# Audio tower with routed experts: expert tiles add to rows of the output in DRAM

### What does this kernel compute?

```python
h = tok(x)                                   # (64, 62, 192)
h = h + attn(_layernorm(h, axis=-1))
# ffn on x2 = _layernorm(h), flattened to 3968 tokens:
route_c = argmax(softmax(x2 @ Wsc + bsc))    # 4 common experts
dropped = _drop_mask(route_c, pmax_c, 992)   # tokens past an expert's capacity, weakest first
common  = ffn_c[route_c](x2) * scale_c       # gelu(x @ W1 + b1) @ W2 + b2, 192 -> 768 -> 192
unique  = ffn_u[route_u](x2) * scale_u       # 4 unique experts
out = h + common + dropped * unique
```

### Which lines change?

While the pairs run, SyncE stores each pair's tokens with their attention from `hb` straight to the output. `x2` and `xs_dram` get two more columns per row: the row of the output that the token belongs to (1 << 20 where there is none, beyond the bounds check) and its weight; VectorE copies them to `meta` with each tile. For every tile, GpSimd gathers the 128 rows of the output by `meta`, VectorE adds the weighted bias and then the weighted result, and GpSimd scatters the sums back to the same rows. The tile stores of SyncE, the gathers at the end and the additions at the end are gone. The 32 scatters of the unique rows are issued in fours beside common tiles 26 to 33, and the first read of a unique tile waits until all common tiles are stored.

```diff
-                             zrow.unsqueeze(1).to_broadcast([P, 2, C2])).then_inc(cleared, 16)
-            with sp.Fori(0, PAIRS - 1) as i:
+                             zrow.unsqueeze(1).to_broadcast([P, 2, ROW])).then_inc(cleared, 16)
+
+            def store_h2(j):
+                sp.wait_ge(dve_seq, h2_of(j + DEPTH))
+                for b in range(2):
+                    sp.dma_start(out_pairs[bass.ds(j, 1), b, :, :].rearrange("j t n -> (j t) n"),
+                                 hb[PAD6 * b:PAD6 * b + T6, :]).then_inc(h2_stored, 16)
+            with sp.Fori(0, DEPTH + 2) as i:
                 sp.wait_ge(xn_ready, i + 1)
                 load_pair(i + 1)
+            with sp.Fori(0, PAIRS - DEPTH - 3) as j:
+                store_h2(j)
+                sp.wait_ge(xn_ready, j + (DEPTH + 3))
+                load_pair(j + (DEPTH + 3))
+            for j in range(PAIRS - DEPTH - 3, PAIRS):
+                store_h2(j)
 
...
-            def steps(g, rows):
+            def steps(g):
 
                 for k in range(2):
-                    sp.wait_ge(xt_ps, 2 * g + (k + 1))
+                    sp.wait_ge(xt_sb, 2 * g + (k + 2))
                     load_tile((2 * g + 2 + k) * P, k)
-                    if rows[k]:
...
             sp.wait_ge(scattered[0], 16 * PAIRS)
             for k in range(2):
                 load_tile(k * P, k)
-            steps(0, (None, "common"))
-            with sp.Fori(0, half - 2) as g:
-                steps(g + 1, ("common", "common"))
+            with sp.Fori(0, half - 1) as g:
+                steps(g)
             sp.wait_ge(scattered[1], 16 * PAIRS)
-            steps(half - 1, ("common", "common"))
-            steps(half, ("common", "unique"))
-            with sp.Fori(0, UNIQUE // 2 - 2) as g:
-                steps(g + (half + 1), ("unique", "unique"))
-            for t in range(TILES - 3, TILES):
-                sp.wait_ge(y_sb, t + 3)
-                store_tile(t, t % 2, "unique")
-
-
-            for q in range(8):
-                sp.wait_ge(mixed_u, (q + 1) * 4)
-                for b in range(2):
-                    sp.dma_start(out[4 * q:4 * q + 4, b, :, :].rearrange("j t n -> t j n"),
-                                 h2[PAD6 * b:PAD6 * b + T6, place(4 * q):place(4 * q) + 4, :]).then_inc(stored, 16)
-            sp.wait_ge(stored, 16 * 16)
+            with sp.Fori(0, TILES // 2 - half) as g:
+                steps(g + (half - 1))
+            for k in range(2):
+                sp.wait_ge(row_stored[k], 16 * (TILES // 2))
 
...
 
-            pool_e.wait_ge(cleared, 16 * TILES // 2)
             offset = bass.IndirectOffsetOnAxis
-            for u in range(2):
-                pool_e.wait_ge(placed, u + 1)
-                for j in range(PAIRS):
-                    nc.gpsimd.indirect_dma_start(xs_dram, offset(ap=dest[:, u, j:j + 1], axis=0), x2[:, place(j), :],
-                                                 None).then_inc(scattered[u], 16)
-
-            pool_e.wait_ge(scattered[1], 16 * PAIRS)
+
+            def scatter(u, j):
+                nc.gpsimd.indirect_dma_start(xs_dram, offset(ap=dest[:, u, j:j + 1], axis=0), x2[:, place(j), :],
+                                             None).then_inc(scattered[u], 16)
+
+            def row_of(t):
+                return offset(ap=meta[:, 2 * t:2 * t + 1].bitcast(U32), axis=0)
+
+            def read_rows(t):
+
+                pool_e.wait_ge(xt_sb, t + 2)
+                pool_e.wait_ge(y_sb, t + 1)
+                nc.gpsimd.indirect_dma_start(h_tok[t % 2], None, out_rows, row_of(t), bounds_check=B * T6 - 1,
+                                             oob_is_err=False).then_inc(row_read[t % 2], 16)
+
+            def store_rows(t):
+                pool_e.wait_ge(y_sb, t + 3)
+                nc.gpsimd.indirect_dma_start(out_rows, row_of(t), y_tok[t % 2], None, bounds_check=B * T6 - 1,
+                                             oob_is_err=False).then_inc(row_stored[t % 2], 16)
+
+            pool_e.wait_ge(placed, 1)
+            for j in range(PAIRS):
+                scatter(0, j)
+            pool_e.wait_ge(h2_stored, 32 * (PAIRS + DEPTH + 1))
+            for t in range(COMMON):
+                read_rows(t)
+                if t >= 2:
+                    store_rows(t - 2)
+                if t >= COMMON - 8:
+                    if t == COMMON - 8:
+                        pool_e.wait_ge(placed, 2)
+                    for j in range(4):
+                        scatter(1, 4 * (t - COMMON + 8) + j)
+            for t in range(COMMON - 2, COMMON):
+                store_rows(t)
+
             for k in range(2):
-                pool_e.wait_ge(y_store[k], 16 * (COMMON // 2 + 1))
-            for j in range(PAIRS):
-                nc.gpsimd.indirect_dma_start(x2[:, place(j), :], None, yc_dram,
-                                             offset(ap=src[:, 0, j:j + 1], axis=0)).then_inc(gathered_c, 16)
-
-            for k in range(2):
-                pool_e.wait_ge(y_store[k], 16 * (TILES // 2 + 1))
-            for j in range(PAIRS):
-                nc.gpsimd.indirect_dma_start(yu[:, j, :], None, yu_dram,
-                                             offset(ap=src[:, 1, j:j + 1], axis=0)).then_inc(gathered_u[j // 8], 16)
+                pool_e.wait_ge(row_stored[k], 16 * len(range(k, COMMON, 2)))
+            for t in range(COMMON, TILES):
+                read_rows(t)
+                if t >= COMMON + 2:
+                    store_rows(t - 2)
+            for t in range(TILES - 2, TILES):
+                store_rows(t)
 
...
+
+            nc.vector.memset(spare(), 0.0).then_inc(h2_stored, 32 * (DEPTH + 1))
...
                 if k == 0:
+                    dve.wait_ge(h2_stored, i * 32 + 32)
                     link(nc.vector.tensor_tensor(hb[:], ps_a[:, 0:C2], projb_sb[:], ALU.add), base)
                     moments(hb[:], base)
                     return
...
                 elif k == 6:
-                    here = bass.ds((i % PAIRS if isinstance(i, int) else i) * C2, C2)
-                    nc.vector.tensor_tensor(h2_flat[:, here], ps_a[:, 0:C2], hp[:], ALU.add)
                     link(nc.vector.tensor_tensor(hb[:], ps_a[:, 0:C2], hp[:], ALU.add), base)
                     moments(hb[:], base)
...
-                    here = bass.ds((i % PAIRS if isinstance(i, int) else i) * C2, C2)
+                    here = bass.ds((i % PAIRS if isinstance(i, int) else i) * ROW, C2)
                     nc.vector.tensor_copy(x2_flat[:, here], xn[:, 0:C2])
...
             dve.wait_ge(cleared, 16 * TILES // 2)
+            nc.vector.tensor_copy(x2[:, :, C2].bitcast(I32), out_ids_sb[:].bitcast(I32))
             with dve.Fori(0, PAIRS - 2) as j:
                 body(j + 1)
...
-                then(nc.vector.tensor_copy(src[:, u, :], row(20)))
-
                 then(nc.vector.tensor_scalar(row(22), row(22), -1.0, 1.0, ALU.mult, ALU.add))
                 then(nc.vector.scalar_tensor_tensor(row(23), ids_sb[:], float(TRASH[u] - base * P), row(22), ALU.add, ALU.mult))
                 then(nc.vector.scalar_tensor_tensor(row(23), row(23), float(base * P), row(20), ALU.add, ALU.add))
                 then(nc.vector.tensor_copy(dest[:, u, :], row(23)))
-                nc.vector.memset(spare(), 0.0).then_inc(placed, 1)
+                if u == 1:
+                    dve.wait_ge(scattered[0], 16 * PAIRS)
+                nc.vector.tensor_copy(x2[:, DEPTH:PAIRS, C2 + 1], wm[:, u, 0:PAIRS - DEPTH])
+                nc.vector.tensor_copy(x2[:, 0:DEPTH, C2 + 1], wm[:, u, PAIRS - DEPTH:PAIRS]).then_inc(placed, 1)
...
-                nc.vector.memset(spare(), 0.0).then_inc(y_store[k], 16)
...
 
             def channel_major(t, k):
                 dve.wait_ge(xt_ps, t + 1)
+                nc.vector.tensor_copy(meta[:, bass.ds(2 * t, 2)], xt_tok[k][:, C2:ROW])
                 nc.vector.tensor_copy(xt_ch[k][:, 0, :], ps_v[:, 0:P])
                 nc.vector.tensor_copy(xt_ch[k][0:CB, 1, :], ps_v[0:CB, P:2 * P]).then_inc(xt_sb, 1)
 
             def expert_rows(t, k, turn):
                 e = dve.value_load(expert[0:1, bass.ds(t, 1)], min_val=0, max_val=2 * NE - 1)
+                weight = meta[:, bass.ds(2 * t + 1, 1)]
+                dve.wait_ge(row_read[k], 16 * turn + 16)
+                nc.vector.scalar_tensor_tensor(h_tok[k], b2_flat[:, bass.ds(e * C2, C2)], weight, h_tok[k],
+                                               ALU.mult, ALU.add).then_inc(row_sum, 1)
                 dve.wait_ge(down_ps, t + 1)
-                dve.wait_ge(y_store[k], 16 * turn + 16)
-                nc.vector.tensor_tensor(y_tok[k], out_banks[k][:, 0:C2], b2_flat[:, bass.ds(e * C2, C2)],
-                                        ALU.add).then_inc(y_sb, 1)
+                if not (isinstance(turn, int) and turn == 0):
+                    dve.wait_ge(row_stored[k], 16 * turn)
+                dve.wait_ge(row_sum, t + 1)
```

(87 more changed lines are left out.)

### Where does the old version spend its time?

One profiled execution on the slowest core, in us unless ns is written; L12 is line 12 of the kernel. 1 busy time (PEld: TensorE's weight loads), 2 busy tenths in 40 slices (PEclk: granted clock), 3 DMA queues, 4 the chain that ended last, 5 costly groups with the idle time before them and its releaser, 6 DMA issues.

```text
span 2695.5 us, 54720 instructions
## 1 busy us (share of the span) xinstructions
PE 2350.1 (87%) x16042; PEld 1352.8 (50%) x16043; DVE 1760.4 (65%) x4398; ACT 1393.0 (52%) x2437; POOL 180.0 (7%) x215
## 2 busy tenths in 40 slices
PE   3999999999999999999999999999998642999960
PEld 1444444444444444444444444444444432999960
DVE  2777777777777777777777777777776454653341
ACT  1556666666666666666656666666664210323310
POOL 2000000000000000000000000000000004042221
PEclk9999999999999999999999999999999755999985
DMA  4000000000000000000000000000000015122212
GB/s 145 6 6 5 5 5 5 6 8 5 5 5 5 5 5 5 5 5 5 5 5 7 7 5 5 5 5 5 5 0 1 1 47 158 38 77 67 65 50 65
DMA packets 59589, 57.92 MB, mean 21 GB/s; under 512 B 12536, under 2 KB 55384, under 8 KB 59424
## 3 DMA queue, kind: packets, MB, share of 16 engines
q1 hardware_dynamic: 53408, 44.86, 5.9%
q0 software_dynamic: 6144, 12.59, 1.6%
HBM read 35.88 MB, written 21.53 MB: 21 GB/s over the span
## 4 chain that ended last, share of the span: by engine, by line
PE 68%; DVE 17%; issue 6%; POOL 2%; ACT 2%; DVEq 1%; SPq 1%; DMA 0%; POOLq 0%; ACTq 0%
PE ps_y L1347 21%; PE ps_c L1347 12%; PE ps_v L1413 5%; PE ps_r L1424 5%; PE ps_c L1336 4%; DVE pool L984 3%; PE ps_r L1571 2%; PE ps_w L1300 2%; PE ps_c L1571 2%; PE ps_y L1561 2%; PE ps_w L1561 2%; PE ps_y L1562 2%; PE ps_w L1562 2%; DVE pool L963 2%; PE ps_w L1319 1%
## 5 line engine op out<-in xcount | busy, mean ns | idle before, releaser
L1347 PE MATMUL ps_y<-pool 128*128 128x500 f32 x1816 | 912.6, 605 | 7.8 <-DVE pool L963 5.7
L750 ACT ACTIVATE pool<-pool,aff_sb 128x500 f32<-128x500 f32 (+2 forms) x557 | 428.2, 769 | 222.4 <-DVE pool L984 221.3
L740 ACT ACTIVATE pool<-pool 128x500 f32<-128x500 f32 (+2 forms) x592 | 337.9, 571 | 379.5 <-DVE pool L971 258.5
L971 DVE TENSOR_TENSOR pool<-ps_y,pool 128x500 f32<-128x500 f32 x454 | 307.7, 678 | 222.3 <-PE ps_y L1347 131.6
L984 DVE TENSOR_TENSOR pool<-pool,ps_r 128x500 f32<-128x500 f32 (+2 forms) x592 | 359.4, 607 | 119.6 <-PE ps_r L1424 82.4
L1347 PE MATMUL ps_c<-pool 128*128 128x500 f32 (+2 forms) x1004 | 417.4, 521 | 17.3 <-ACT pool L734 15.0
L1347 PEld LDWEIGHTS ps_y<-pool 128*128 128x128 f32 x1816 | 299.6, 190 | 218.0 <-issue 170.8
L963 DVE TENSOR_TENSOR pool<-pool 128x500 f32<-128x500 f32 x454 | 286.4, 672 | 16.5 <-ACT pool L718 12.8
L1424 PEld LDWEIGHTS ps_r<-parts,select_sb 128*128 128x128 bf16 x2368 | 147.3, 98 | 294.6 <-issue 224.3
L1424 PE MATMUL ps_r<-parts,select_sb 128*128 128x125 bf16 (+2 forms) x2368 | 220.0, 214 | 35.3 <-DVE pool L984 24.7
L1347 PEld LDWEIGHTS ps_c<-pool 128*128 128x128 f32 x1004 | 171.5, 195 | 147.7 <-issue 82.5
(11 more groups left out here) (229 smaller groups left out, 3143.9 us busy)
## 6 DMA issues: line engine op xcount, KB each, us to landing
pool<-in_xt SPq DMA_DIRECT2D x480, 19.5 KB
xs_dram<-h SPq DMA_DIRECT2D x31, 192.0 KB, 2.9
pool<-xs_dram SPq DMA_DIRECT2D x62, 96.0 KB, 1.9
pool<-in_w SPq DMA_DIRECT2D x8, 576.0 KB
yc_dram<-pool SPq DMA_DIRECT2D x34, 96.0 KB
pool<-in_w SPq DMA_DIRECT2D x8, 384.0 KB
out_dram<-h SPq DMA_DIRECT2D x16, 186.0 KB
yu_dram<-pool SPq DMA_DIRECT2D x28, 96.0 KB
```

The costliest lines, as they stand in the source:

```text
L740: nc.scalar.activation(sq[:, k % 2, 0:n], ycp[:, k % YCOPIES, 0:n], ACT.Square).then_inc(sq_done, 1)
L750: nc.scalar.activation(dst, src, ACT.Identity if layer == 7 else ACT.Gelu, bias=aff_sb[:, 1, layer:layer + 1], scale=aff_sb[:, 0, layer:la ...
L971: nc.vector.tensor_tensor(ycp[:, k % YCOPIES, :], ps_y[:, 0 if first else 1, 0:N], shared, ALU.add).then_inc(added, 1)
L1347: return mm(wide(bank), w, rows, start=start, stop=stop)
```

### How long did it take before?

| what | value |
|---|---|
| time, median of 3 | 2695.48 us |
| the profiled execution's own time | 2697.31 us |
| span of its profile | 2695.5 us |
| mean granted TensorE clock | 0.946 of full |
| TensorE busy | 2350.1 us (87%) |
| VectorE busy | 1760.4 us (65%) |
| ScalarE busy | 1393.0 us (52%) |
| GpSimd busy | 180.0 us (7%) |

### What was expected?

TensorE was taken to set the pace in the expert tiles, 4.85 us per result, with everything after the last result on the path. Sum: 2695.5 - 87 + 27 + 4 + 3 = 2642 us, range 2620 to 2665 us.

### Did it help?

Change in run time: -1.7%.

The changed kernel took 2650.99 us, the median of four runs (2644.23 to 2654.0), against 2695.19 us before: a ratio of 0.9832, 95% interval 0.982 to 0.9844. That is 44.2 us less; 2642 us was forecast. The profiled execution is the fastest of the four: 2644.23 us, span 2642.4 us.

What follows compares the result with a forecast made beforehand.

Steps and rivals of the forecast that it cites:

- The tail: After the last expert result: 93 us of gathers, additions and output stores go, one scatter and the closing remain; 87 us gained.
- Ordinary tiles: Expert tiles: two GpSimd issues take 2.5 of 4.85 us, gathers land in time, VectorE's 0.36 us addition fits its 1.70 us wait.
- the feared landing of 10 us: Strongest opposing case: row gathers land after 10 us, not 3.7; 1.5 us more per tile, 2735 us; chance of slower 0.04.
- The bunched scatters: Tiles 26 to 33: six issues each, 61 us against 39 us, then last scatters hold tile 34; 27 us lost.
- the clock's return: After the gap in the expert tiles, the granted clock's return was estimated to cost 4 us.
- the wait between common and unique tiles: Between common and unique expert tiles: this wait, together with code now unrolled, was estimated to cost 3 us.
- Main loop: The token store added in the main loop was claimed to be off the path, with no term in the sum.

### Why the first tiles are slower

While VectorE searches for the dropped tokens between the results of tiles 1 to 15, it had little time to spare. Its waits from 2300 to 2345 us, first in the kernel before, then after (total, count, longest):

```profile
DVE pool L1203 <- issue: 3.6, 4, 0.9
DVE pool L1216 <- PE ps_c L1571: 2.7, 4, 0.7
...
DVE pool L1216 <- PE ps_r L1571: 2.0, 4, 0.5
```

```profile
DVE pool L1247 <- issue: 4.9, 8, 0.7
DVE pool L1233 <- PE ps_w L1583: 2.8, 3, 1.0
```

Before, the results (L1216) waited 0.5 to 0.7 us for TensorE. After, no result waits for TensorE, while the added operation (L1247) takes 0.42 us and has 0.6 us of the engine's own time ahead of it. The last run takes it away, with the wait for it:

```diff
-                nc.vector.scalar_tensor_tensor(h_tok[k], b2_flat[:, bass.ds(e * C2, C2)], weight, h_tok[k],
-                                               ALU.mult, ALU.add).then_inc(row_sum, 1)
...
-                dve.wait_ge(row_sum, t + 1)
```

> The changed kernel without the first of its two additions on VectorE per tile (the weighted bias onto the gathered rows), so the bias of the second expert layer is left out. Theory (while VectorE also runs the search for the dropped tokens, its added work is on the path): from the result of tile 0 to that of tile 15 the kernel takes 87 to 88 us, as before the change, and not the 91.3 us of the changed kernel; the later tiles keep 4.85 us. Rival (the gather of the rows is what slows these tiles): 91 us stay.

Measured in a single execution: 2644.81 us, span 2643.0 us. Tiles 0 to 15 take 88.09 us, against 87.09 us before the change and 91.29 us in the changed kernel (90.79 to 91.80 us in the three runs that keep the addition). Results wait for TensorE again, 0.7 to 0.9 us at most:

```profile
DVE pool L1250 <- PE ps_r L1589: 3.5, 5, 0.9
...
DVE pool L1250 <- PE ps_c L1589: 2.6, 4, 0.7
```

The gathers are still there, so it is VectorE's added work that costs 3.2 of these 4.2 us. The remaining 1.0 us was not taken apart.

No run was made for the 3.8 us more between first scatter and tile 0 (2.0 to 4.1 us in the other traces of this code), but the traces show where they go. TensorE starts on tile 0 at 2279.18 us before and at 2269.55 us after, and the granted clock returns from 0.50 to 1.00 later in the second. Two windows of the kernel before, then two of the kernel after:

```profile
2279.00:2286.00 7.00, 6.25 (x28) 5.57 (x28) 1.62 (x5) 0.78 (x2) 0.00 (x0) 0.53 0.07 21
2286.00:2292.00 6.00, 5.43 (x44) 5.42 (x44) 2.12 (x7) 2.47 (x4) 0.00 (x0) 1.00 0.07 20
```

```profile
2270.00:2284.00 14.00, 12.71 (x57) 12.01 (x56) 3.70 (x13) 2.61 (x5) 2.52 (x2) 0.50 0.11 30
2284.00:2286.00 2.00, 2.00 (x14) 2.00 (x14) 0.56 (x2) 0.63 (x1) 0.00 (x0) 0.93 0.19 50
```

Before, the clock is back 6.4 us after that start and the result of tile 0 comes 12.7 us after it; after the change it is 14.7 and 16.3 us. The other traces keep that order: 6.3 and 6.8 us with 12.7 and 12.9 us in the kernel before, and 8.0, 12.2, 14.5 and 14.8 us with 14.4, 15.4, 16.3 and 16.3 us in the changed code. Why the clock returns later there stays open.

### Why was the prediction right in its main part, and where it missed?

The main cause of the result: the stretch after the last expert tile falls from 93.6 us to 7.2 us (-86.4 us), and 35 us of that are given back in the middle of the expert tiles, where 32 scatters were put beside eight tiles. With a few smaller costs in the first tiles the median falls by 44.2 us, from 2695.19 to 2650.99 us; 53 us less were forecast, 2642 us.

**The tail: right, 87 us forecast, 86.4 us measured.** Storing tokens in the main loop and adding by tile leaves one scatter after the last result. The forecast took gathers, additions and output stores as one sum. The runs showed two chains side by side. Leaving out the last 32 gathers alone took 7.4 us off the kernel before; leaving out 14 of 16 output stores alone took 33 us off. That the forecast of this term came so near does not test how it was made up. The stores ran at 47 GB/s with a DMA share of 0.14, which is 2.2 of 16 engines, and 62 token rows were the outermost size of each. The Trainium skill, "DMA: Bandwidth & Descriptors", section "Why a DMA increments its semaphore by 16 and not by 1", says that a DMA uses the largest number of engines up to 16 that divides the slowest dimension of both of its access patterns; for 62 rows that is two. The trace agrees: 2 of 16 is 0.125, against the 0.14 measured. No run gave the stores another shape.

**Ordinary tiles: right from tile 16 on, wrong before.** Forecast was that gather and store fit GpSimd's time, that a gather lands in time, and that the added operation fits into the 1.70 us for which VectorE waits for TensorE before each result. Gathers landed in 2.7 us against 3.7 us assumed, so the feared landing of 10 us did not come, and the pace stayed at 4.85 us. But the 1.70 us was read at tiles 24 and 25. In tiles 1 to 15 VectorE also runs the search; in the first ten of them the wait was 0.5 to 0.7 us, and in two of the others there was none. The changed kernel took 4.2 us more from tile 0 to tile 15; without the added operation it took 1.0 us more. This step failed: a wait read in one stretch was used for the whole stage. Another 3.8 us, for which the forecast had no term, came before the result of tile 0, where the granted clock stayed at 0.50 for 14.7 us of TensorE's work instead of 6.4 us. Together this is 8 us, nearly the whole miss of 9 us.

**The bunched scatters: right in mechanism, and right in the sum by luck.** Forecast was that six issues a tile do not fit beside tiles 26 to 33 and that the last scatters then hold tile 34, 27 us in all; with 4 us for the clock's return, and 3 us for the wait between common and unique tiles and for unrolled code, 34 us. Tiles 25 to 37 took 35.2 us more (11.0 up to tile 31, 23.0 at tile 32, 1.2 after). But TensorE's second-layer product after its idle 25.14 us took 3.85 us instead of 2.12 us, which is 1.7 us for the clock, at 0.50 until then, where 4 us were allowed, and with all scatters of the unique rows left out, tiles 15 to 37 were at 0.4 us over their time before the change, so the wait between common and unique tiles costs under 1 us. The 35.2 us less these two leave 33 us where 27 us were forecast: counted from the gather of tile 26, TensorE began on tile 34 after 66.6 us (65 forecast), and tile 32 was done after 72.0 us (67 forecast), where the pace of 4.85 us would have had it at 37.9 us (40 forecast). Spread in twos over 16 tiles, the same scatters gave 2629.9 us; in fours four tiles earlier, 2636.67 us; left out, 2614.08 us. Of the 35 us, 16 us go with the late load of tile 34, the slower product included, and 19 us are the backlog of issues, six a tile at 1.3 us each against a pace of 4.85 us.

**Main loop: nothing against it.** The stores of the tokens there were called off the path. Traces of the changed code reach the first scatter anywhere from 2225.6 to 2234.4 us, and the kernel before from 2234.0 to 2235.5 us. Whether the change takes a few us off here is left open. The profiled execution, 6.8 us under the median, had the earliest of these times, 9.8 us before the kernel before; that its 2644.23 us (span 2642.4 us) lie so near to the forecast of 2642 us is luck.

### What carries over to other kernels?

Results that are final early should leave early: here leaving out 14 of the 16 stores that ran behind everything else saved 33 us, leaving out the gathers to which the chain of waits gave the tail 7.4 us, and two chains that end near each other both have to go before the end moves. Work moved under a bound engine is free only as far as the issuing engine's time per step lasts; count issues per step (here six of 1.3 us against 4.85 us), and see that the last of a bunch does not gate the next stage's first load. Read an engine's spare time in every stretch in which you add work to it, not in the smoothest one (here 0.5 to 0.7 us in the first tiles, 1.70 us in the later ones).

### What did the runs show of the hardware?

Indirect DMAs of 128 rows come out of GpSimd at one per 1.26 us, of which 0.96 us are in the instruction and 0.30 us between two, whether they gather or scatter and whether the rows have 768 or 776 bytes; with the bounds check the instruction took 1.0 to 1.2 us. In the changed kernel they landed 2.4 to 2.7 us after issue (medians); the 32 gathers issued in a row at the end of the kernel before took 3.7 us. The Trainium skill, "Perfetto Trace Analysis", section "DMA Instruction — SWDGE (GPSIMD)", says that the recorded end of such an instruction is the last descriptor written and not the data moved; the trace agrees, with 0.96 us in the instruction and 2.5 us to landing.

Stores whose outermost size is 62 moved 47 GB/s: 3 MB of them as a tail took 69 to 74 us from the first issue to the end of the span. With two such stores per pair in the main loop, that loop was not longer (first scatter at 2225.6 to 2234.4 us, against 2234.0 to 2235.5 us without them).

While GpSimd issued the 32 scatters before tile 0, TensorE was busy for 7.08 us of 38 us (kernel before, 2240 to 2278 us) at a granted clock of 0.50. The clock was back at 1.00 between 6.3 and 14.8 us after TensorE's start on tile 0, and the later it came back, the later came the result of tile 0 (12.7 to 16.3 us after that start).
